# A recommendation tower on one core: the last cold feature's transposes move across the stage's border, and the tail's order of work changes with them

**Trace summary.** One profiled execution on the slowest core, in us unless ns is written; L12 is line 12 of the kernel. 1 busy time (PEld: TensorE's weight loads), 2 busy tenths in 40 slices (PEclk: granted clock), 3 DMA queues, 4 the chain that ended last, 5 costly groups with the idle time before them and its releaser, 6 DMA issues.

```text
span 367.3 us, 13404 instructions
## 1 busy us (share of the span) xinstructions
PE 332.6 (91%) x6048; PEld 303.3 (83%) x6048; DVE 223.5 (61%) x277; ACT 164.6 (45%) x261; POOL 257.8 (70%) x280
## 2 busy tenths in 40 slices
PE   0496887999999999999999999999999999999795
PEld 0495877998899978988899978988899978988594
DVE  3999946914788348934698347934698347910321
ACT  3899332743145432554245432654245441644321
POOL 6777777777777777777777777777777777777200
PEclk9999899999999999999999999999999999999989
DMA  6997233331343226332444214322343214111000
GB/s 221 376 383 237 81 94 92 95 97 57 74 108 104 64 57 105 98 83 64 78 109 100 71 51 105 103 79 64 77 107 102 71 51 51 56 50 53 27 4 0
DMA packets 19235, 35.81 MB, mean 98 GB/s; under 512 B 6672, under 2 KB 9104, under 8 KB 19216
## 3 DMA queue, kind: packets, MB, share of 16 engines
q0 software_dynamic: 8704, 17.84, 18.8%
q1 hardware_dynamic: 10512, 17.72, 16.4%
HBM read 35.53 MB, written 0.01 MB: 97 GB/s over the span
## 4 chain that ended last, share of the span: by engine, by line
POOL 61%; issue 21%; PE 15%; DMA 1%; ACT 1%; DVE 0%; DVEq 0%
POOL rows L298 61%; PE bankT L320 5%; PE gram L351 3%; PE bankH L373 1%; PE bankH L382 1%; PE bankT L336 1%; PE bankT L416 1%; PE bankH L409 1%; PE gram L409 1%; ACT featT L506 1%; DMA rows<-in_tbl,idx 1%; DMA idx<-in_cold_ids 1%; PE bankH L371 1%; PE bankH L407 0%; ACT featT L518 0%
## 5 line engine op out<-in xcount | busy, mean ns | idle before, releaser
L298 POOL DMA_INDIRECT rows<-in_tbl,idx x272 | 256.9, 945 | 84.3 <-issue 82.6
L645 DVE TENSOR_TENSOR onehot<-ids_wide,row_no 128x2048 fp32r<-128x2048 int32 (+1 forms) x72 | 170.3, 2400 | 66.4 <-PE bankT L320 60.7
L320 PE MATMUL bankT<-onehot,table_high 128*128 128x256 f32 x608 | 154.4, 293 | 15.8 <-DVE table_low L628 13.9
L320 PE MATMUL bankT<-onehot,table_low 128*128 128x256 f32 x608 | 149.9, 286 | 1.0 <-issue 1.0
L320 PEld LDWEIGHTS bankT<-onehot,table_high 128*128 128x128 f32 x608 | 118.0, 194 | 18.0 <-issue 15.6
L320 PEld LDWEIGHTS bankT<-onehot,table_low 128*128 128x128 f32 x608 | 118.2, 194 | 0.0
L506 ACT COPY featT<-bankT 128x512 f32<-128x512 f32 (+1 forms) x80 | 83.3, 1091 | 41.9 <-PE bankT L336 41.9
L518 ACT COPY featT<-bankT 128x256 f32<-128x256 f32 (+1 forms) x80 | 44.0, 671 | 102.7 <-PE gram L351 51.6
L351 PEld LDWEIGHTS gram<-featT 128*32 128x32 f32 x4096 | 45.9, 110 | 23.7 <-issue 19.6
L351 PE MATMUL gram<-featT 128*32 128x26 f32 x4096 | 56.0, 195 | 10.1 <-issue 5.7
L651 DVE STREAM_TRANSPOSE arena<-gram 128x832 f32<-128x832 f32 x16 | 16.8, 1049 | 61.0 <-PE gram L351 61.0
(11 more groups left out here) (42 smaller groups left out, 101.0 us busy)
## 6 DMA issues: line engine op xcount, KB each, us to landing
ids_wide<-in_hot_ids SPq DMA_DIRECT2D x32, 256.0 KB, 3.4
rows<-in_tbl,idx POOLq DMA_INDIRECT x272, 2.8
arena<-in_tbl SPq DMA_DIRECT2D x7, 512.0 KB, 6.3
arena<-in_tbl SPq DMA_DIRECT2D x2, 640.0 KB, 6.2
dense_in<-in_dense SPq DMA_DIRECT2D x8, 128.0 KB, 2.4
ids_wide<-in_hot_ids SPq DMA_DIRECT2D x8, 128.0 KB
wp<-in_w_pairs SPq DMA_DIRECT2D x1, 768.0 KB, 6.8
w2s<-in_w SPq DMA_DIRECT2D x1, 512.0 KB, 7.1
```

The costliest lines, as they stand in the source:

```text
L298: nc.gpsimd.indirect_dma_start(rows[side][:, slot, :], None, cold[slot][:, :], bass.IndirectOffsetOnAxis(ap=idx[:, i * SIDES + side, slot: ...
L320: last = nc.tensor.matmul(o, table[h][x][:, c, :], onehot[n % RING][:, at:at + SB], start=not begun, stop=c == CH[h] - 1 and x == 1, skip_ ...
L645: nc.vector.tensor_tensor(made, given, row_no_of(h0, chunks).broadcast_to(shape), ALU.is_equal)\
```

**Starting point.**

| what | value |
| --- | --- |
| median of 3 runs | 371.6 us (369.01 to 372.91) |
| the profiled execution: its own time | 369.11 us |
| its span | 367.3 us |
| TensorE matmul busy | 332.6 us (91%) |
| GpSimd busy | 257.8 us (70%) |
| VectorE busy, ScalarE busy | 223.5 us (61%), 164.6 us (45%) |
| chain that ended last, by engine | GpSimd 61%, issue 21%, TensorE 15% |
| last gather begins | 341.76 us |
| `pairs` of side 0 packed for the tail (last copy ends) | 344.66 us |
| packing of one triangle, after its transposition | 0.84 us |
| one layer-1 block of a side in the tail (start to start) | 0.89 us |
| last instruction of VectorE ends | 363.86 us |

**Reference program.**

```python
e = jnp.stack([tbl_0[ids[:, 0]], ..., tbl_25[ids[:, 25]]], axis=1)          # 2048 x 26 x 128
combined = jnp.concatenate([dense[:, None, :], e], axis=1)                  # 27 vectors a sample
pairs = jnp.einsum('bnd,bmd->bnm', combined, combined)[:, _TRIU_I, _TRIU_J] # 351 products
h = jnp.concatenate([dense, pairs, dense], axis=1)                          # 607 columns
h = jnp.maximum(h @ W_top1 + b_top1, 0.0)                                   # 512
h = jnp.maximum(h @ W_top2 + b_top2, 0.0)                                   # 256
y = h @ W_top3
```

**Change tried.** The single transpose of side 1's last cold group, with its copy on ScalarE, goes from the end of a step to the next one, behind its first one-hot piece; the second one-hot piece is split by table, with half of Gram of side 1 behind each part. In the tail, pairs and two of the four layer-1 blocks of side 0 stand ahead of that last transpose; Gram of side 1 is cut into quarters with layer-1 blocks and a term of layer 2 between them. For side 1 the bias of layer 2 is laid into PSUM by a matmul with the identity, and the addition on VectorE falls away. Side 0's layer-1 blocks swap their `bankH` banks.

```diff
--- before.py
+++ after.py
@@ -199,7 +199,7 @@
 
         def last_hidden1_at(side, m):
             if side == 0:
-                return bankH[m % 2][:, m // 2 * P:(m // 2 + 1) * P]
+                return bankH[1 - m % 2][:, m // 2 * P:(m // 2 + 1) * P]
             g = m % 2 * (S // 2) + m // 2 * (P // S)
             return gram[:, g:g + P // S, :].rearrange("p g j -> p (g j)")
 
@@ -302,26 +302,32 @@
 
         @block.tensor
         def _(pe):
-            def hot_piece(i, n):
+            def hot_piece(i, n, tables=None):
+
 
                 lot, chunks = PIECES[n]
-                k, count = visit(i, "hot", 0, lot)
-                begun = n > 0 and PIECES[n - 1][0] == lot
+                count = len(LOTS[lot])
+                k, before = visit(i, "hot", 0, lot)
+                tables = range(count) if tables is None else tables
+                begun = tables[0] > 0 or n > 0 and PIECES[n - 1][0] == lot
                 if not begun:
-                    wait(pe, bankT_free[k], count)
-                pe.wait_ge(onehot_ready, i * NP + (n + 1))
-                for t, h in enumerate(LOTS[lot]):
+                    wait(pe, bankT_free[k], before)
+                if tables[0] == 0:
+                    pe.wait_ge(onehot_ready, i * NP + (n + 1))
+                for t in tables:
+                    h = LOTS[lot][t]
                     if isinstance(i, int) and i == 0:
                         pe.wait_ge(split_ready, h + 1)
                     o = bankT[k][:, t * SB:(t + 1) * SB]
                     for m, c in enumerate(chunks):
-                        at = (m * len(LOTS[lot]) + t) * SB
+                        at = (m * count + t) * SB
                         for x in range(2):
                             last = nc.tensor.matmul(o, table[h][x][:, c, :], onehot[n % RING][:, at:at + SB],
                                                     start=not begun, stop=c == CH[h] - 1 and x == 1,
                                                     skip_group_check=True)
                             begun = True
-                last.then_inc(onehot_used, 1)
+                if tables[-1] == count - 1:
+                    last.then_inc(onehot_used, 1)
 
             def hot_lot(i, lot):
                 for n in range(NP):
@@ -336,21 +342,21 @@
                     last = nc.tensor.transpose(bankT[k][:, n * P:(n + 1) * P], rows[side][:, slot, :], ident[:, :])
                 last.then_inc(bankT_full[k], 1)
 
-            def products(i, side, half):
-
-
-                if half == 0:
+            def products(i, side, share, shares=2):
+
+
+                if share == 0:
                     upto = visits(i).index(("hot", 0, NL - 1) if side == 0 else ("cold", 1, NG - 1))
                     for k in range(NT):
                         pe.wait_ge(bankT_free[k], i * PER_STEP[k] + BANK[:upto + 1].count(k))
                     wait(pe, square_ready, i * SIDES + side)
                 x = featT[side]
-                for g in range(half * S // 2, (half + 1) * S // 2):
+                for g in range(share * S // shares, (share + 1) * S // shares):
                     for a in range(P // S):
                         at = (a * S + g) * N
                         last = nc.tensor.matmul(gram[a * S:(a + 1) * S, g, 0:N - 1], x[:, at:at + S],
                                                 x[:, at + 1:at + N], start=True, stop=True)
-                if half == 1:
+                if share == shares - 1:
                     last.then_inc(gram_full, 1)
 
             def transpose_pairs(i, side):
@@ -393,29 +399,39 @@
                                                pairs[side][:, c * P:(c + 1) * P], ident[:, :])
                 last.then_inc(pairsT_full, 1)
 
-            def last_layer1(i, side):
-
-                if side == 0:
-                    pe.wait_ge(denseT_ready, i + 1)
+            def last_layer1(i, side, m):
+
+                if m == 0:
+                    if side == 0:
+                        pe.wait_ge(denseT_ready, i + 1)
+                    pe.wait_ge(pairsT_ready, i * SIDES + (side + 1))
+                if m == 1 and side == 0:
+
                     pe.wait_ge(y_ready, i + 1)
-                pe.wait_ge(pairsT_ready, i * SIDES + (side + 1))
                 b = slice(side * P, (side + 1) * P)
-                for m in range(M1):
-                    if m > 1:
-                        pe.wait_ge(last_hid1_ready, side * M1 + (m - 1))
-                    o, w = last_hidden1_at(side, m), slice(m * P, (m + 1) * P)
-                    nc.tensor.matmul(o, wd[:, w], denseT[:, b], start=True, stop=False)
-                    for c in range(C):
-                        last = nc.tensor.matmul(o, wp[:, c, w], pairsT[:, c, b], start=False, stop=c == C - 1)
-                    last.then_inc(last_hid1_full, 1)
-
-            def last_layer2(side):
-
-                for c in range(M1):
+                if m > 1:
+                    pe.wait_ge(last_hid1_ready, side * M1 + (m - 1))
+                o, w = last_hidden1_at(side, m), slice(m * P, (m + 1) * P)
+                nc.tensor.matmul(o, wd[:, w], denseT[:, b], start=True, stop=False)
+                for c in range(C):
+                    last = nc.tensor.matmul(o, wp[:, c, w], pairsT[:, c, b], start=False, stop=c == C - 1)
+                last.then_inc(last_hid1_full, 1)
+
+            def last_bias():
+
+                pe.wait_ge(pairsT_ready, (STEPS - 1) * SIDES + 1)
+                nc.tensor.matmul(bankT[0][:, 0:H2], ident[:, :], b2s[:, :], start=True, stop=False,
+                                 skip_group_check=True)
+
+            def last_layer2(side, terms):
+
+                for c in terms:
                     pe.wait_ge(last_hid1_ready, side * M1 + (c + 1))
                     last = nc.tensor.matmul(bankT[2 - 2 * side][:, 0:H2], hid1[:, c, side * P:(side + 1) * P],
-                                            w2s[:, c, :], start=c == 0, stop=c == M1 - 1)
-                last.then_inc(last_hid2_full, 1)
+                                            w2s[:, c, :], start=side == 0 and c == 0, stop=c == M1 - 1,
+                                            skip_group_check=True)
+                if M1 - 1 in terms:
+                    last.then_inc(last_hid2_full, 1)
 
             def step(i, first=False):
 
@@ -423,10 +439,11 @@
                 b = i - 1
                 hot_piece(i, 0)
                 if not first:
-                    products(b, 1, 0)
-                hot_piece(i, 1)
-                if not first:
-                    products(b, 1, 1)
+                    transpose_group(b, 1, NG - 1)
+                for t in range(2):
+                    hot_piece(i, 1, [t])
+                    if not first:
+                        products(b, 1, t)
                 transpose_group(i, 0, 0)
                 hot_lot(i, 1)
                 transpose_group(i, 0, 1)
@@ -460,7 +477,6 @@
                 if not first:
                     layer2(b, 1, range(M1 // 2, M1))
                 transpose_group(i, 1, 3)
-                transpose_group(i, 1, 4)
 
             for side in range(SIDES):
                 pe.wait_ge(slack_ready, side + 1)
@@ -472,13 +488,22 @@
                 step(i)
             last = STEPS - 1
             last_pairs(last, 0)
-            products(last, 1, 0)
-            products(last, 1, 1)
-            last_layer1(last, 0)
+            last_layer1(last, 0, 0)
+            last_layer1(last, 0, 1)
+            transpose_group(last, 1, NG - 1)
+            products(last, 1, 0, 4)
+            last_layer1(last, 0, 2)
+            products(last, 1, 1, 4)
+            last_layer1(last, 0, 3)
+            products(last, 1, 2, 4)
+            last_layer2(0, range(1))
+            products(last, 1, 3, 4)
+            last_layer2(0, range(1, M1))
             last_pairs(last, 1)
-            last_layer2(0)
-            last_layer1(last, 1)
-            last_layer2(1)
+            last_bias()
+            for m in range(M1):
+                last_layer1(last, 1, m)
+            last_layer2(1, range(M1))
 
         @block.scalar
         def _(act):
@@ -541,14 +566,15 @@
                     last = nc.scalar.activation(hid1[:, m, :], hidden1_at(m), ACT.Relu, bias=b1s[:, m:m + 1])
                 last.then_inc(hid1_ready, 1)
 
-            def last_hidden1(side):
-                for m in range(M1):
+            def last_hidden1(side, blocks):
+                for m in blocks:
                     act.wait_ge(last_hid1_full, side * M1 + (m + 1))
                     nc.scalar.activation(hid1[:, m, side * P:(side + 1) * P], last_hidden1_at(side, m), ACT.Relu,
                                          bias=b1s[:, m:m + 1]).then_inc(last_hid1_ready, 1)
 
             def step(i):
                 b = i - 1
+                copy_cold(b, 1, NG - 1)
                 copy_hot(i, 0)
                 copy_cold(i, 0, 0)
                 copy_hot(i, 1)
@@ -569,7 +595,6 @@
                 copy_cold(i, 1, 1)
```

(14 more changed lines are left out.)

**Predicted.** The prediction took GpSimd's gathers to bound the loop, which it put at no change. In the tail, 0.43 us of bias addition and 0.2 us of the start gave some 0.6 us less: 371.0 us, range 369.2 to 372.8.

**Effect.** Run time went up by 4.4%.

The change made the kernel slower: 387.91 us in the median of 4 runs (385.25 to 390.32) against 371.37 us before (369.01 to 372.91), a ratio of 1.0444 with a 95% interval of 1.0396 to 1.0493. The profiled execution took 388.51 us, its span is 386.7 us.

A forecast was written before the change was run, and what follows sets the result against it.

The forecast's parts named there:

- GpSimd sets the pace of the eight steps: Loop: GpSimd's 272 gathers, 256.9 us plus 82.6 us of issue gaps, 339.5 us in all, set the time.
- TensorE keeps up: Loop: TensorE stays level with the gathers, waiting 0.29 us for the very last gathered row.
- I put the loop at no change: Loop: the new border removes only small waits that the next gather gives back and adds no matmuls; no change.
- The tail was forecast 0.6 us shorter: Behind the last row: the bias addition of 0.43 us and 0.2 us of the start fall away.
- 4.1 was forecast: Tail: pairs, two layer-1 blocks, last transpose and its copy come before Gram of side 1, until about 348.9 us.
- in place of 5.0: Tail: Gram of side 1, 3.03 us without the gap, ends near 353.9 us with two blocks and a layer-2 term between.
- the forecast had 3.4 us: Tail: after Gram, transposition 1.05, packing 0.84, transposes and a copy 0.50 us each; layer 1 of side 1 near 357.3 us.
- The bias addition: End of the tail: side 1's bias addition of 0.43 us no longer stands at the end.
- The stated way to the other side: Tail: the 2.00 us issue gap returns ahead of Gram's end, giving about 373.0 us; no chance of its own stated.

**Why the prediction was wrong.**

The change was forecast to make no difference in the loop and 0.6 us in the tail, 371.0 us in all, and the kernel took 387.91. The main cause: the change moved Gram of side 1 against a 1 KB store of results that goes out at the head of every step from the third on, in 128 pieces of 8 bytes. In the microseconds behind that store TensorE stops within Gram, which needs 256 matmuls with a weight load each, though it waits for nothing that the profile shows. With the store alone issued elsewhere the changed kernel takes 0.9991 of the time before (0.9956 to 1.0025); with the loads of hot ids (256 KB each, issued right behind the store) alone held back instead, and the store left, it took 385 to 398 us.

- That GpSimd sets the pace of the eight steps was right before the change, and its gathers are as long after it (339.9 us with their gaps, against 339.5). That TensorE keeps up was right by a small margin: in the whole execution before, its matmuls waited for gathered rows only twice, 0.8 us in all. So there was next to nothing to absorb a loss on TensorE: after the change the last gather begins at 342.20 us (341.76 before), and the tail begins only at 362.55 us.
- The step that failed was "I put the loop at no change", on the ground that no matmul is added in it. The amount of work stayed, its place against a transfer did not. Before, in one step, the first half of Gram began with the store (138.69 and 138.77 us), was done 1.75 us later, and 16 one-hot matmuls of 2 us stood ahead of the second half. After, the first half of the same step begins 0.4 us behind the store, and at 1.8 us for a half it would end 2.2 us behind it; TensorE stopped within it. Only 8 one-hot matmuls stand ahead of the second half. In the last six steps Gram of side 1 took 38.0 us in place of 23.7, and some of the matmuls around it ran at a granted clock of 0.50 after TensorE had stood still. The tail began 17.7 us late.
- Which part of the change moved Gram: with the border and tail of the change but the second one-hot piece whole, and Gram where it was, the ratio is 1.0091 (1.0050 to 1.0133); with the split alone and border and tail as before, 1.0311 (1.0138 to 1.0485). So by the middle values most of the loss is the split's. It is not a matter of the distance between the halves alone: with a whole one-hot piece of 16 matmuls between them, but Gram begun a piece later, the ratio was 1.0356 (1.0225 to 1.0487).
- The tail was forecast 0.6 us shorter and came out 1.7 us longer. Gram began 4.2 us into it where 4.1 was forecast, but from start to end it took 7.4 us in place of 5.0: issue gaps of 1.14 and 0.25 us, which the forecast had left out, two layer-1 blocks of 1.08 us in place of 0.89, and 0.6 us for a term of layer 2, for which the sum had left 0.2. From Gram's end to layer 1 of side 1 the forecast had 3.4 us, though the terms that it names add up to 2.9; 3.3 was measured. The bias addition did fall away at the end. The stated way to the other side, a gap that returns within the tail, did happen, and was small beside the loop.

That the store is needed for the stalls of these steps, and that the loads are not, is shown. Why the order before mostly escaped is not. The time behind the store does not settle it: a second half of Gram that began 3.8 us behind it ran through before the change, and one that began 3.8 us behind it broke off in the changed kernel with the loads held. The old order had stalls of its own, of 3.37 us for a half in one of its last six steps.

**What to carry to other kernels.**

Where two engines are level, as GpSimd and TensorE here, a reordering of the one without slack can't be taken as neutral because no work is added: look at what transfers run beside the stretch that moves, small stores too. Issue gaps on an engine that has work and waits for nothing can be a sign of this; take the transfers near them away one at a time to find which it is. Here it was enough to issue the same small store some 20 us later, among one-hot matmuls that start 0.12 us apart, where a half of Gram has 128 matmuls in 1.8 us.

**What the runs showed of the hardware.**

Behind the store of 1 KB in pieces of 8 bytes other transfers stood nearly still as well. DMA in slices of 0.15 us, first the busy share in tenths, then GB/s: 143 to 149 us of the changed kernel, with the store issued at 143.81 and the loads of ids at 144.20 us.

```profile
DMA  0000191000040990000000000000900410001333
GB/s 0 0 0 0 55 355 28 0 0 0 0 7 1 164 246 0 0 0 0 0 0 0 0 27 0 0 0 0 68 0 0 41 14 14 27 14 55 123 137 137
```

And 137 to 143 us with the store alone moved away, the loads issued at 137.63 us:

```profile
DMA  0049300000095925566947642024547976599064
GB/s 0 0 82 218 137 0 0 0 0 0 0 273 68 164 109 191 191 232 246 287 178 219 219 150 96 0 55 109 150 164 273 259 191 205 191 178 218 14 219 191
```

With the store near, hardly a byte moves from 145.25 to 147.2 us, though GpSimd issues a gather every 1.25 us, and the loads' traffic starts only towards 148.3 us, 4.1 us after their issue; TensorE stops at 145.81 us, within that stretch. Without the store the loads' traffic runs from 139 us on, 1.3 us after their issue. The kernel before shows a like stretch behind its store (mostly 14 GB/s or less from 141.3 to 144 us), yet its second half, begun at 142.55 us, ran through in 1.81 us; a quiet DMA alone is not yet a stall. The Trainium skill says in "Runtime: NRT & Kernel Launch", section "Instruction fetch mechanics", that a sequencer fetches its coming instructions through a DMA queue of its own while the engine works. That would fit a stall in a stretch in which DMA stands still, but the fetches themselves are not in the trace, which records 19 instruction packets in the whole span. Of the 12 of queue 8 none lies between 100 and 360 us, where the loop's stalls are; four lie between 40 and 60 us, where Gram has an issue gap of 3.24 us ahead of any store, and one between 366 and 371 us, where the tail's gap of 1.14 us is. So it is not shown that the stalls of the loop are waits for instructions. The Trainium skill's page "DMA: Bandwidth & Descriptors", section "Specifications", says that below 512 B the DMA does a read-modify-write; no run here varied the size of the pieces, so whether that is the reason stays open.
